# Matrix frames run ahead of row frames 16 to 14, most of the counts product stands between the last row frames, and VectorE makes the evictions into the ring's pad

## The chip, the cores and the metric

One NeuronCore of a Trainium2 chip. The metric is the device time of one execution in microseconds (us). TensorE (PE) multiplies into PSUM; VectorE (DVE), ScalarE (ACT) and GpSimd (POOL) do the rest; SyncE (SP) only issues DMAs. The engines run on their own and wait for each other by semaphores. PEld is TensorE's loading of weights.

## The reference, cut to what matters

A graph of 3125 nodes with 64 features and 103125 edges (src, dst, one of 16 types, a weight) goes through four layers, each followed by a residual and a layer norm.

```
# L0, relational: edge e carries feat[src] @ weight[type], summed by dst
msg = msg + h_src * mask[:, None] @ weight[r];  out = segment_sum(msg, dst)
x = _layernorm(x + L0)
# L1, mean of neighbours: agg = segment_sum(x[src], dst) / max(deg, 1); concat(agg, x) @ W.T + b
x = _layernorm(x + L1)
# L2: segment_sum(x[src] * edge_weight, dst)
x = _layernorm(x + L2)
# L3: four more weighted sums (spmm), |differences| of them, a 64-wide fc, a PReLU
x = _layernorm(x + L3)
```

## The kernel before

The kernel never sums edges one by one. It builds two dense 3125 x 3125 matrices in DRAM, `counts_t` (edges between two nodes) and `weights_t` (their summed weights), and then does L1, L2 and L3 as six products of the node features with these matrices.

**Building.** The 103125 edges are 806 tiles of 128, sorted by dst; 4 tiles are a frame (202 frames), 7 frames a block (29 blocks). A Fori loop of 14 iterations, of two blocks each, and a tail of 6 frames go over them. A frame is used twice. As a *matrix frame* (`frame_sums`): VectorE compares an iota with the edges' source offsets (`sel_f`, L905) and with their keys (`key_b`, L908); ScalarE multiplies the keys by the weights (`key_w`, L661) and casts `sel_f` to bf16 (`sel_b`, L665); TensorE clears two PSUM banks (`zero`, L1175) and adds 4 + 4 products (L1204). The result covers 20 destination nodes of both matrices. It goes to `stage`, a ring of two 125-node halves with a pad of 20 columns at either end: VectorE adds the first node (`first_node`, L877), then ScalarE copies the other 19 to the place in the ring (L648) and a second time to the pad (L649), which holds what ran past the ring's end. PSUM has room for two frames. As a *row frame* (`frame_rows`): GpSimd gathers the 512 rows of `rel_rows` (x times the 16 relation matrices, made in the prologue) with 4 indirect DMAs (L571) into `gathered`, which holds two blocks; VectorE builds the destination selector `dsel` (L915), TensorE sums by dst (L1214). Once per block VectorE takes the sum out (`block_out`, L882 to L885), TensorE shifts it (L1186) and VectorE adds it to `acc` (`block_add`, L891).

Each engine's order within a frame is written out: VectorE sel, key, first node of the frame before, dsel; ScalarE key_w, sel_b, evictions of the frame before; TensorE clear, sums, rows. VectorE and ScalarE read `tab_q`, `tab_q2` and `tab_need` per frame by register loads (`range_of`, L415), two each. SyncE waits for each block of 125 nodes to be finished, stores it with 10 DMAs (L467) and waits for them to land. A second path (`If flag > 0`) is for inputs whose edges don't fit the frames; it is not taken here.

**After the building.** norm 0 gives `x1` (L1012 to L1023); x1 is transposed (L1095) and multiplied by `wb_t` (L1267, "own"). Then the counts product: `counts_t` is read back in 45 slices (9 column groups x 5 groups `cg` of 5 node chunks, 937.5 KB each, 312.5 KB in the last column group) through a ring of 5 slots (L499), each with 5 matmuls (L1280); ScalarE copies each group to `y_t` (L683), and L1291 turns `y_t` to nodes. Five products with `weights_t` follow; the first of them also loads 15 slices that stay resident (L508). The ring of slots, `x1t` and `stage` lie in the same memory, so loads begin when the last block is stored.

**Prologue.** SyncE's queue issues the loads of x, src, type, weight and of 12 small weights, then 13 stores of `rel_rows` (L456). VectorE computes the keys (L743 to L754), copies some of the `y` units out of PSUM (L760) and makes the tables (L785 to L860).

## Time and profile before

| | us |
|---|---|
| device time, median of 3 runs | 1713.93 (1710.1 to 1722.79) |
| profiled execution, device time | 1713.2 |
| its span, first to last instruction | 1711.4 |
| PE busy in the span | 1398.8 (82%) |
| ACT busy | 861.7 (50%) |
| POOL busy | 775.5 (45%) |
| DVE busy | 738.6 (43%) |

The loop and its tail take the span from 78 to 1088 us, the counts product ends at 1223 us, the five weighted products at 1659 us. In the rows below, times are us from the span's start; "idle before" names what ended an engine's wait, where "issue" is a wait for nothing that the profile shows. A line is that of the kernel above. SPq, DVEq and so on are the engines' sequencers.

### The profile page before, as it was taken

The numbers are of one execution on the slowest core, as the hardware profiler recorded it, in microseconds if no ns is written. First come the engines' busy times: TensorE is split into PE (matmuls) and PEld (weight loads), VectorE is DVE, ScalarE is ACT, GpSimd is POOL, SyncE is SP. The second block draws the span as 40 slices with busy tenths as digits, with TensorE's granted clock in tenths as the row PEclk, the third lists the DMA queues.
The fourth block names the chain that finished last, engine by engine and source line by source line (L and its number), as shares of the span: only waits on it lengthen the run. The fifth ranks groups of instructions, "written<-read, shape, count | busy, mean of one in ns | idle before, by whom it ended". The sixth has DMA issues, their size and how long they took to land.

```text
span 1711.4 us, 28809 instructions
## 1 busy us (share of the span) xinstructions
PE 1398.8 (82%) x7998; PEld 948.2 (55%) x7999; DVE 738.6 (43%) x2909; ACT 861.7 (50%) x1568; POOL 775.5 (45%) x830
## 2 busy tenths in 40 slices
PE   6597968887868889696888878679699799999994
PEld 2275646665647667574666656523335355545464
DVE  3675657765747665574665757300200200000024
ACT  4386868876868777795887969400000100000002
POOL 1477777777777777777777777000000000000000
PEclk9697989989889887896988989689899899999996
DMA  8427759877676666675688759789997778788840
GB/s 241 154 44 108 110 81 127 129 110 109 97 107 101 103 102 101 103 117 87 102 122 115 110 89 133 97 360 421 394 419 304 284 289 337 288 337 313 331 190 19
DMA packets 236033, 307.41 MB, mean 180 GB/s; under 512 B 189606, under 2 KB 192890, under 8 KB 235866
## 3 DMA queue, kind: packets, MB, share of 16 engines
q1 hardware_dynamic: 207170, 278.54, 62.9%
q0 software_dynamic: 25792, 26.46, 9.0%
q10 hardware_dynamic: 2904, 0.94, 0.3%
q14 instruction: 154, 1.26, 0.3%
q8 instruction: 13, 0.21, 0.0%
HBM read 211.95 MB, written 93.91 MB: 179 GB/s over the span
## 4 chain that ended last, share of the span: by engine, by line
PE 33%; DVE 17%; DMA 16%; issue 12%; ACT 7%; DVEq 7%; SPq 3%; ACTq 3%; POOL 2%
PE ps L1280 17%; PE ps L1204 10%; DMA body<-weights_t 7%; DVEq L415 6%; DVE body L905 5%; DMA body<-counts_t 4%; DVE body L908 4%; ACT body L661 3%; DVE body L915 3%; ACTq L415 2%; SPq L467 2%; POOL body L571 2%; DMA body<-rel_rows,body 2%; ACT body L649 2%; PE ps L1291 2%
## 5 line engine op out<-in xcount | busy, mean ns | idle before, releaser
L571 POOL DMA_INDIRECT body<-rel_rows,body x806 | 769.5, 955 | 245.9 <-issue 241.0
L1204 PE MATMUL ps<-body 128*128 128x175 f32 (+5 forms) x2418 | 518.1, 370 | 171.5 <-ACT body L661 171.4
L1204 PEld LDWEIGHTS ps<-body 128*128 128x128 f32 (+1 forms) x2418 | 390.9, 177 | 333.4 <-ACT body L661 251.7
L1280 PE MATMUL ps<-body 128*64 128x375 f32 (+1 forms) x2700 | 455.3, 464 | 53.0 <-DVE body L1023 23.5
L661 ACT ACTIVATE body<-body 128x175 f32<-128x175 bf16 (+3 forms) x808 | 328.0, 478 | 215.1 <-DVE body L908 195.0
L1280 PEld LDWEIGHTS ps<-body 128*64 128x64 f32 x2700 | 213.0, 136 | 291.3 <-issue 172.9
L905 DVE TENSOR_SCALAR body<-body 128x128 f32<-128x128 f32 x808 | 184.1, 306 | 231.5 <-issue 224.2
L683 ACT COPY y_t<-ps 128x375 f32<-128x375 f32 (+2 forms) x54 | 24.2, 449 | 487.4 <-PE ps L1280 487.4
L908 DVE TENSOR_SCALAR body<-body 128x175 bf16<-128x175 f32 (+3 forms) x808 | 236.8, 354 | 0.0
L1214 PE MATMUL ps<-body 128*128 128x65 f32 x1612 | 217.4, 281 | 15.7 <-DMA body<-rel_rows,body 15.7
L1214 PEld LDWEIGHTS ps<-body 128*128 128x128 f32 x1612 | 212.6, 204 | 21.0 <-issue 15.6
L648 ACT COPY body<-ps 128x950 f32 x203 | 197.3, 972 | 20.5 <-DVE body L877 18.5
L649 ACT COPY body<-ps 128x950 f32 x203 | 197.1, 971 | 0.0
L915 DVE TENSOR_SCALAR body<-body 128x128 f32<-128x128 f32 x808 | 179.9, 300 | 0.0
L1065 DVE COPY body<-ps 128x1024 f32<-128x1024 f32 x4 | 4.9, 1224 | 309.1 <-PE ps L1280 309.1
L1175 PE MATMUL ps<-body 1*128 1x500 bf16 x407 | 124.6, 387 | 7.5 <-DVEq L865 7.5
L665 ACT CAST body<-body 128x512 bf16<-128x512 f32 x202 | 122.0, 604 | 0.0
L877 DVE TENSOR_TENSOR body<-body,ps 128x50 f32 x203 | 49.4, 243 | 150.2 <-PE ps L1204 136.9
L1042 DVE TENSOR_TENSOR x<-ps,rdeg 128x1600 f32<-128x1600 f32 x1 | 1.8, 1825 | 106.3 <-PE ps L1291 106.3
L1048 DVE TENSOR_TENSOR x<-ps,body 128x1600 f32<-128x1600 f32 x1 | 1.8, 1825 | 91.0 <-PE ps L1291 91.0
L1175 PEld LDWEIGHTS ps<-body 1*128 1x128 bf16 x407 | 22.6, 94 | 22.6 <-issue 8.3
L1115 PE MATMUL ps<-rel_sb,body 64*128 64x512 f32 x100 | 28.2, 676 | 6.7 <-DVE body L760 6.5
(166 smaller groups left out, 434.1 us busy)
## 6 DMA issues: line engine op xcount, KB each, us to landing
body<-weights_t SPq DMA_DIRECT2D x140, 937.5 KB, 8.5
weights_t<-body SPq DMA_DIRECT2D x120, 312.5 KB
counts_t<-body SPq DMA_DIRECT2D x120, 312.5 KB
body<-counts_t SPq DMA_DIRECT2D x40, 937.5 KB, 9.1
body<-rel_rows,body POOLq DMA_INDIRECT x806
rel_rows<-body SPq DMA_DIRECT2D x12, 1024.0 KB, 8.0
body<-weights_t_last SPq DMA_DIRECT2D x25, 312.5 KB, 4.8
weights_t_last<-body SPq DMA_DIRECT2D x5, 312.5 KB
```

The source lines that it names most:

```text
L415: return eng.value_load(table[0:1, bass.ds(n, 1)], min_val=least, max_val=most)
L571: pool.indirect_dma_start(out=gathered[:, b % 2, G * k + s, 0:F], out_offset=None, in_=y_dram[:, :], in_offset=bass.IndirectOffsetOnAxis(a ...
L648: act.copy(stage[:, :, :, bass.ds(q + 1, FW - 1)], frame)
L649: act.copy(stage[:, :, :, bass.ds(q2 + 1, FW - 1)], frame).then_inc(evicted, 1)
L661: last = act.activation(key_w[:, b, KO[s]:KO[s] + KW[s]], key_b[:, b, KO[s]:KO[s] + KW[s]], ACT.Copy, scale=e_stage[:, half, G * k + s, 2:3])
L905: last = v.tensor_scalar(sel_f[:, b, s, :], iota_f[:, 0:P], e_stage[:, half, G * k + s, 0:1], None, ALU.is_equal)
L908: last = v.tensor_scalar(key_b[:, b, KO[s]:KO[s] + KW[s]], iota_f[:, CH * SUB[s][0]:CH * SUB[s][1]], e_stage[:, half, G * k + s, 1:2], Non ...
L915: last = v.tensor_scalar(dsel[:, b, s, :], iota_f[:, 0:P], e_stage[:, half, G * k + s, 3:4], None, ALU.is_equal)
L1175: return pe.matmul(ps[:, bank, 0:width], zero_row[0:1, 0:P], zero_row[0:1, 0:width], start=True, stop=False, skip_group_check=True)
L1204: last = pe.matmul(ps[:, 2 * b + m, CH * SUB[s][0]:CH * SUB[s][1]], sel[:, b, s, :], key[:, b, KO[s]:KO[s] + KW[s]], start=False, stop=(s ...
L1214: last = pe.matmul(ps[:, 6 + half, 0:D1], dsel[:, b, s, :], gathered[:, half, G * k + s, :], start=(k == 0 and s == 0), stop=(last_one and ...
L1280: last = pe.matmul(o, x[:, c, :], m[:, 0:blocks, ci, :], start=(c < 2), stop=(c >= CH - 2))
```

## The change

1. **16 to 14.** The loop has 12 iterations (`LOOPS`) of 16 matrix frames and 14 row frames: step j does matrix frame j of its half (`SF = 8`) and row frame j-1 (none at j = 0). A tail does the last 10 matrix frames with 7 row frames (`AHEAD`). 27 row frames (blocks 25 to 28, from `MID`) are left for after the last matrix frame. Edge data are staged apart for the two kinds (`e_stage`, `d_stage`).
2. **Counts product between row frames.** norm 0 and "own" are done for the first 20 chunks (`FIRST_C`) after 2 and 4 of these row frames; then the 36 slices with cg 0 to 3 (`FIRST_ORDER`) are multiplied, one or two ahead of each of the other 23 row frames. norm 1 then does chunks 20 to 24, and the 9 slices with cg 4 follow, their sums added to `y_t` by VectorE.
3. **Evictions.** ScalarE copies only to the ring; VectorE copies to the pad, behind the first node's add.
4. **Registers.** The three tables are one (`tab_frame`), read once per frame by VectorE and by ScalarE and split by register arithmetic.
5. **No clearing.** The first matmul of each bank starts the sum (`start=(s == 0)`); `zero` is called no more in the loop.
6. **Prologue.** dst and type change queues (SP and ACT); the 12 small loads go to GpSimd's queue; fewer `y` units for VectorE (4, not 7); edge transposes and the two `bound` matmuls stand between the y units.

```diff
+SF = 8
+LOOPS = 12
+SUMS = 2 * SF * LOOPS
+ROWS = 2 * KF * LOOPS
+AHEAD = [0, 1, 1, 0, 1, 1, 0, 1, 1, 1]
+MID = NB - 4
+FIRST_C = 20
-Y_DVE = (5, 8, 11, 14, 17, 20, 23)
+Y_DVE = (11, 14, 17, 20)
...
+        def frame_values(eng, f):
+            packed = eng.value_load(tab_frame[0:1, bass.ds(f, 1)], min_val=512 * 32, max_val=512 * 32 * CH + 512 * 32 * 2)
...
+            for n, (g, cg) in enumerate(FIRST_ORDER):
+                sp.wait_ge(slice_used, n + 1)
...
@@ scalar: put_out
-                act.copy(stage[:, :, :, bass.ds(q + 1, FW - 1)], frame)
-                act.copy(stage[:, :, :, bass.ds(q2 + 1, FW - 1)], frame).then_inc(evicted, 1)
+                act.copy(stage[:, :, :, bass.ds(q + 1, FW - 1)], frame).then_inc(evicted, 1)
@@ vector: first_node
-                v.tensor_tensor(a, a, ps[:, 2 * b:2 * b + 2, 0:CH], ALU.add).then_inc(added, 1)
+                v.tensor_tensor(a, a, ps[:, 2 * b:2 * b + 2, 0:CH], ALU.add)
+                v.tensor_copy(stage[:, :, :, bass.ds(q2 + 1, FW - 1)],
+                              ps[:, 2 * b:2 * b + 2, 0:FC].rearrange("p m (d c) -> p m c d", c=CH)[:, :, :, 1:FW]).then_inc(added, 1)
@@ vector: after the last matrix frame
+            block_rows(MID, (0, 1))
+            norm(0, acc[:, 0:CH, 0:F], x1, x1).then_inc(x1_first, 1)
+            block_rows(MID, range(2, 6))
...
@@ tensor: frame_sums
-                zero(2 * b, FC)
-                zero(2 * b + 1, FC)
...
-                                         start=False, stop=(s == tiles - 1), skip_group_check=True)
+                                         start=(s == 0), stop=(s == tiles - 1), skip_group_check=True)
@@ tensor: the loop
+            with pe.Fori(0, LOOPS) as it:
+                for j in range(2 * SF):
+                    half, k = j // SF, j % SF - 1
+                    frame_sums(2 * SF * it + j, j % 2, G)
+                    if k >= 0:
...
+                        frame_rows(i, half, k, KF * i + k, (KF * half + k) % 2, 16 * G * it + 16 * G, G, k == KF - 1)
@@ tensor: after the last matrix frame
+            for i, (b, k) in enumerate(rest[4:]):
+                for n in range(early * i // len(rest[4:]), early * (i + 1) // len(rest[4:])):
...
+                    slice_sums(n)
+                rows_of(b, k)
```

On VectorE, in the loop, from the last key of one matrix frame to the sel of the next; before:

```order
L908 TENSOR_SCALAR body<-body 128x275
L874 REGISTER_ALU [waits self_ready,blk_free]
L877 ISA [waits evicted,win_done]
L877 TENSOR_TENSOR body<-body,ps 128x50
L915 TENSOR_SCALAR body<-body 128x128 [waits rel_done]
L915 TENSOR_SCALAR body<-body 128x128 x3
L415 ISA
L415 TENSOR_LOAD body
L415 ISA x3
L415 TENSOR_LOAD body
L415 ISA x2
L905 TENSOR_SCALAR body<-body 128x128 [waits win_done]
```

The same place in the changed kernel (L931 is the first node's add, L932 the pad's copy, L964 dsel, L952 sel):

```order
L956 TENSOR_SCALAR body<-body 128x275
L926 REGISTER_ALU
L928 REGISTER_ALU [waits blk_free]
L931 ISA [waits evicted,win_done]
L931 TENSOR_TENSOR body<-body,ps 128x50
L932 ISA
L932 COPY body<-ps 128x50x19
L962 REGISTER_ALU
L964 TENSOR_SCALAR body<-body 128x128 [waits rel_done]
L964 TENSOR_SCALAR body<-body 128x128 x3
L952 TENSOR_SCALAR body<-body 128x128 [waits win_done]
L952 TENSOR_SCALAR body<-body 128x128 x3
```

A 950-element copy has come in behind the add, and the two loads have gone from behind dsel; one load now stands behind sel.

On ScalarE, from the cast of one frame to the first multiplication of the next; before:

```order
L665 CAST body<-body 128x512 [waits self_ready]
L643 REGISTER_ALU
L648 ISA [waits added,evicted]
L648 COPY body<-ps 128x50x19
L649 ISA
L649 COPY body<-ps 128x50x19
L415 ISA
L415 TENSOR_LOAD body
L415 ISA x3
L415 TENSOR_LOAD body
L415 ISA x2
L661 ACTIVATE body<-body 128x175 [waits key_ready]
```

The same place in the changed kernel:

```order
L702 CAST body<-body 128x512 [waits self_ready]
L687 REGISTER_ALU
L692 ISA [waits added,evicted]
L692 COPY body<-ps 128x50x19
L442 ISA
L442 TENSOR_LOAD body
L442 ISA x2
L698 ACTIVATE body<-body 128x175 [waits key_ready]
```

One of the two copies and one of the two loads have gone.

On TensorE, behind the last matrix frame of the changed kernel, where "own" (L1407) ends and slices of the counts product (L1420) stand between row frames (L1339):

```order
L1407 MATMUL ps<-wb_t,body 128x64 [waits x1t_copied]
L1407 MATMUL ps<-wb_t,body 128x64 x19
L1420 MATMUL ps<-body 64x375 [waits slice_landed_0,y_end_set]
L1420 MATMUL ps<-body 64x375 x4
L1339 MATMUL ps<-body 128x65 [waits rows_landed_1_4,dsel_ready]
L1339 MATMUL ps<-body 128x65 x3
L1420 MATMUL ps<-body 64x375 [waits slice_landed_1]
L1420 MATMUL ps<-body 64x375 x4
L1420 MATMUL ps<-body 64x375 [waits slice_landed_2]
L1420 MATMUL ps<-body 64x375 x4
L1339 MATMUL ps<-body 128x65 [waits rows_landed_1_5,dsel_ready]
L1339 MATMUL ps<-body 128x65 x3
```

Before, all slices came behind all row frames; now a row frame waits in TensorE's queue behind the slice ahead of it.

## Rows read from the trace of the kernel before

**Rows 1.** The page's costliest groups: count, busy, mean ns | idle before.

```profile
L571 POOL DMA_INDIRECT body<-rel_rows,body x806 | 769.5, 955 | 245.9 <-issue 241.0
L1214 PE MATMUL ps<-body 128*128 128x65 f32 x1612 | 217.4, 281 | 15.7 <-DMA body<-rel_rows,body 15.7
```

**Rows 2.** Busy by stretch: PE, PEld, DVE, ACT, POOL busy (count), PEclk, DMA share, GB/s.

```profile
730.00:768.00 38.00, 33.81 (x208) 26.54 (x208) 28.24 (x123) 36.08 (x68) 28.86 (x31) 1.00 0.79 121
300.00:1000.00 700.00, 566.63 (x3125) 441.89 (x3125) 430.19 (x1879) 538.64 (x994) 530.26 (x558) 0.88 0.72 108
```

**Rows 3.** Timeline of VectorE: start, duration, line, shape [idle before].

```profile
78.46 1.02 DVE L905 TENSOR_SCALAR body<-body 128x128 f32<-128x128 f32 x4 [2.28 <-issue]
...
655.37 0.88 DVE L905 TENSOR_SCALAR body<-body 128x128 f32<-128x128 f32 x4
...
661.92 1.03 DVE L905 TENSOR_SCALAR body<-body 128x128 f32<-128x128 f32 x4 [0.56 <-issue]
...
730.47 0.88 DVE L905 TENSOR_SCALAR body<-body 128x128 f32<-128x128 f32 x4 [0.62 <-issue]
...
767.66 0.88 DVE L905 TENSOR_SCALAR body<-body 128x128 f32<-128x128 f32 x4 [1.15 <-issue]
...
1053.95 0.88 DVE L905 TENSOR_SCALAR body<-body 128x128 f32<-128x128 f32 x4 [1.22 <-issue]
```

**Rows 4.** One frame's chain through three engines, timeline of all.

```profile
485.68 1.09 DVE L908 TENSOR_SCALAR body<-body 128x175 bf16<-128x175 f32 x4
...
486.80 1.62 ACT L661 ACTIVATE body<-body 128x175 f32<-128x175 bf16 x4
...
488.48 2.24 PE L1204 MATMUL ps<-body 128*128 128x175 f32 x12 [0.20 <-ACT body L661]
```

**Rows 5.** The loop's jump back, timeline of all engines.

```profile
497.04 0.88 DVE L905 TENSOR_SCALAR body<-body 128x128 f32<-128x128 f32 x4 [8.92 <-issue]
...
504.77 1.29 ACT L661 ACTIVATE body<-body 128x225 f32<-128x225 bf16 x3 [5.31 <-issue]
...
506.11 4.22 PE L1204 MATMUL ps<-body 128*128 128x175 f32 x12 [11.93 <-ACT body L661]
```

**Rows 6.** VectorE's copies out of PSUM in the prologue, timeline.

```profile
48.17 1.23 DVE L760 COPY body<-ps 128x1024 f32<-128x1024 f32 x1 [1.54 <-PE ps L1115]
...
54.59 1.03 DVE L776 COPY body<-ps 128x840 f32<-128x840 f32 x1 [5.18 <-PE ps L1152]
```

**Rows 7.** From the last eviction to the first slice, timeline of all engines.

```profile
1087.29 0.98 ACT L649 COPY body<-ps 128x950 f32 x1
...
1103.98 9.40 PE L1267 MATMUL ps<-wb_t,body 64*128 64x64 f32 x50 [0.44 <-ACT body L703]
...
1121.80 8.94 PE L1280 MATMUL ps<-body 128*64 128x375 f32 x40 [8.42 <-DMA body<-counts_t]
```

**Rows 8.** The chain that ended last, in order of time: start, duration, what.

```profile
1157.43 9.08 DMA body<-counts_t
1166.56 2.12 PE ps L1280 x10
...
1223.58 1.84 DVE x L1042
...
1266.51 20.66 DMA body<-weights_t
...
1337.63 59.43 PE ps L1280 x351
```

**Rows 9.** Queues in the prologue and ahead of the second product, timeline.

```profile
17.13 0.58 SPq L441 DMA_DIRECT2D body<-l_w  x1
...
23.98 28.53 SPq L456 DMA_DIRECT2D rel_rows<-body  x13
...
59.07 0.20 POOL L564 MEMSET body<- 128x56 f32 x1 [45.78 <-DMA rel_rows<-body]
...
1214.66 2.40 SPq L508 DMA_DIRECT2D body<-weights_t  x5
```

More of the change, by code:

```diff
@@ L180, in build @@
         blk_row = body.take([P, NB + 1])
-        count_f = body.take([P, TILES])
         counts = body.take([P, 3])
@@ L596, in _ @@
                 pool.sem_inc(pool_passed, 1)
+            for b in range(MID, NB):
+                gather(b)
         @block.scalar
@@ L672, in _, with frame_sums @@
-            with act.Fori(0, LOOPS) as it:
-                step(2 * it, 0, KF)
-                step(2 * it + 1, 1, KF)
-            step(NB - 1, 0, LAST_F)
-            q, q2 = frame_tables(NF - 1)
-            put_out(NF - 1, (NF - 1) % 2, q, q2)
-            act.wait_ge(x_through, 1)
+                act.copy(stage[:, :, :, bass.ds(q + 1, FW - 1)], frame).then_inc(evicted, 1)
+            def frame_sums(f, b, half, s0):
+                q, _, _ = frame_values(act, f)
+                act.wait_ge(key_ready, f + 1)
+                for s in range(G):
+                    last = act.activation(key_w[:, b, KO[s]:KO[s] + KW[s]], key_b[:, b, KO[s]:KO[s] + KW[s]], ACT.Copy,
+                                          scale=e_stage[:, half, s0 + s, 2:3])
+                last.then_inc(keyw_ready, 1)
+                act.wait_ge(self_ready, f + 1)
+                act.copy(sel_b[:, b, :, :], sel_f[:, b, :, :]).then_inc(sel_ready, 1)
+                return q
@@ L680, in sums @@
+            for j in range(NF - SUMS):
+                f = SUMS + j
+                q = frame_sums(f, f % 2, j // SF, G * (j % SF))
+                if j == 3:
+                    at = ST * (2 * LOOPS + 1)
+                    act.copy(e_stage[:, 1, 0:G * NF - at, :], e_all[:, at:G * NF, 0:3]).then_inc(staged, 1)
+                put_out(f - 1, 1 - f % 2, q)
+            q, _, _ = frame_values(act, NF)
+            put_out(NF - 1, (NF - 1) % 2, q)
             def sums(gg, p, g, width=GN):
@@ L910, in step @@
-                    last.then_inc(key_ready, 1)
-                    v.wait_ge(self_ready, f + 1)
-                    first_node(f - 1, 1 - b, q, need)
-                    v.wait_ge(rel_done, f + 1)
-                    for s in range(G):
-                        last = v.tensor_scalar(dsel[:, b, s, :], iota_f[:, 0:P], e_stage[:, half, G * k + s, 3:4], None, ALU.is_equal)
-                    last.then_inc(dsel_ready, 1)
+                    frame_rows(ROWS + k, k % 2, staged_rows(0, k))
                     if k == 1:
-                        block_out(i - 1, 1 - half, i)
+                        block_out(i - 1, 1, i)
@@ new lines, in _ @@
+            v.wait_ge(own_added, 3)
+            v.tensor_tensor(cur[:, 0:FIRST_C, :], ln_c[:, 0:FIRST_C, :], bias.to_broadcast([P, FIRST_C, F]), ALU.add).then_inc(own_read, 1)
+            block_rows(MID, (6,))
+            for b in range(MID + 1, NB):
+                block_rows(b, range(frames_of(b)))
+            block_out(NB - 1, 0, NB, LAST_F)
+            c0 = range_of(v, tab_c0, NB, CH - 1)
+            block_add(NB - 1, c0)
+            v.wait_ge(acc_added, NB + 2)
+            v.wait_ge(own_read, 1)
@@ L1136, in _, with bounds @@
             pe.wait_ge(rel_loaded, 32)
-            for u in range(12):
+            def bounds(k):
+                if k:
+                    pe.wait_ge(bound_copied, k)
+                for a in range(2):
+                    last = pe.matmul(ps[:, 4 + a, 0:TPB // 2], pick[:, k, :], e_dst[:, TPB // 2 * a:TPB // 2 * a + TPB // 2], start=True, stop=True)
+                last.then_inc(bound_put, 1)
+            for u in range(8):
                 y_unit(u)
             edges((0, 1))
-            for u in range(12, 18):
+            for u in range(8, 12):
                 y_unit(u)
             edges((2, 3))
-            for u in range(18, UNITS):
+            for u in range(12, 15):
                 y_unit(u)
@@ new lines, in x1_turned, with own @@
+            def x1_turned(q):
+                if q >= 2:
+                    pe.wait_ge(x1t_copied, q - 1)
+                for c in range(4 * q, min(4 * q + 4, CH)):
+                    last = pe.transpose(ps[0:F, 2 + q % 2, P * (c % 4):P * (c % 4) + P], x1[:, c, :], ident[:, :])
+                last.then_inc(x1t_put, 1)
+            def own(a, b, place):
+                for c in range(a, b):
+                    last = pe.matmul(place(c), x1t[:, c * P:c * P + P], wb_t[:, :], start=True, stop=True)
+                last.then_inc(own_put, 1)
@@ new lines, in _ @@
+            rest = [(b, k) for b in range(MID, NB) for k in range(frames_of(b))]
+            for b, k in rest[0:2]:
+                rows_of(b, k)
+            pe.wait_ge(x1_first, 1)
+            for q in range(FIRST_C // 4):
+                x1_turned(q)
+            for b, k in rest[2:4]:
+                rows_of(b, k)
+            pe.wait_ge(x1t_copied, FIRST_C // 4)
+            own(0, FIRST_C, lambda c: ps[:, (2, 3, 5)[c // 8], F * (c % 8):F * (c % 8) + F])
+            pe.wait_ge(y_end_set, 1)
```

454 lines of the change are left out of this document (277 added, 177 removed).

## Prediction, made before the changed kernel ran

> **What bounds the kernel now.** I read the page's costliest groups, then the busy time by stretch, then the timeline of the loop and the chain from its end. From 78 to 1088 us two things run at one pace. GpSimd issues 806 gathers of 955 ns with 0.3 us between them and waits for almost nothing: 769.5 + 241.0 = 1010.5 us, so 14 row frames (56 gathers) cost 70.2 us [rows 1]. The matrix frames take (1053.95 - 78.46) / 14 = 69.7 us per iteration of 14 [rows 3]. They are not held by the gathers: TensorE waited 15.7 us in all for gathered rows [rows 1], 1.1 us per iteration, so the other engines need 68.6 by themselves. In a stretch with the clock granted in full, 9 frames took 767.66 - 730.47 = 37.2 us, 4.13 each [rows 3], and there ScalarE was busy 36.08 of 38 us, VectorE 28.24, TensorE 33.81 [rows 2]. ScalarE sets the frame. 14 x 4.13 = 57.8; the other 11 are the loop's jump back (VectorE idle 8.9 us, later ScalarE 5.3 [rows 5]) and frames at half clock (1.2 instead of 2.4 GHz), whose sums take 4.22 us instead of 2.24 and which are 661.92 - 655.37 = 6.55 apart [rows 3, 4, 5].
>
> After the last eviction (1088.3) it takes 33.5 us to the first slice (1121.8) [rows 7], then each slice takes (9.08 + 2.12 + 0.2) / 5 = 2.28, set by DMA [rows 8], until 1223.6 [rows 8]: 135.3 us in all.
>
> **The loop.** *ScalarE* loses a 0.98 us copy per frame [rows 7] and a register load. 36.08 / 38 x 4.13 = 3.92 busy per frame becomes about 3.0: it no longer sets the pace. *VectorE* gets a 950-element copy out of PSUM, which before doesn't show on it. Its nearest rows: 840 elements 1.03 us, 1024 elements 1.23 [rows 6]; by these 1.15, of which 0.05 to 0.1 overlaps its neighbours. The bounds are ScalarE's 0.98 for the very same copy and 1.23; I take 1.1. The Trainium skill has a rule against this move: "VectorE: DVE Perf Modes", section on the TRN2 errata, prices a PSUM source at 120 cycles plus one per element at 0.96 GHz, and on ScalarE at 172 plus one at 1.2 GHz; by it 950 elements cost an estimated 1.11 us on VectorE and 0.94 on ScalarE, and the 840-element row agrees (1.00 estimated, 1.03 measured).
>
> VectorE's busy time per frame becomes 28.24 / 38 x 4.13 + 1.1 = 4.17 us [rows 2, 3]. The two register loads that stood exposed behind dsel become one behind sel, with the copy, dsel and sel ahead of it for cover; without that cover it would add some 0.5 us, as idle gaps of 0.6 to 1.15 us ahead of L905 with two loads show [rows 3]. Nor can a frame be shorter for another reason: from its last key (485.68 + 1.09) through ScalarE (starts 486.80) to the end of its sums (488.48 + 2.24 = 490.72) are 3.95 us [rows 4], with the hand-over 4.1, and the first node's add waits for it. So a frame with rows costs 4.2 (before 4.13) and one without rows, where VectorE has only 4.17 - 0.87 of work, still 4.1. **Moving the copy gains nothing**: VectorE takes over ScalarE's place at the same pace.
>
> TensorE loses the clearing, which at half clock is on the path: there I take 0.5 us per frame, for some 2.6 such frames per iteration (a clock of 0.88 [rows 2] is half clock for 24% of 70 us, 16.8 us, by 6.5). At full clock it hides behind the wait for key_w.
>
> An iteration then costs: 68.6 + 2 frames without rows 8.2 + 0.07 x 12 = 0.8 - 1.3 at half clock + 0.9 for more clock dips, as TensorE is idle more (a choice: half a dip of 1.9 us) = **77.2 us** for 16 matrix and 14 row frames. That is over GpSimd's 70.2, so gathers now wait for buffers and cost nothing. Bounds: 73 if the frames without rows cost 3.3 and nothing is added, 86 if the copy costs 1.23, the load is exposed (0.6 x 14 together) and the jumps don't overlap.
>
> **The prologue.** The first y store is issued at 23.98, behind 12 small loads from 17.13 on [rows 9]: 6.8 us that leave this queue; gathers (59.1 before) start as much earlier. VectorE does three y copies of 1.23 us less, and bounds and transposes, which stood behind all y units, come among them. I take 12.5 us off the first sel (78.5 to 66); the bounds are 5 and 17.
>
> **End of the building.** 66 + 12 x 77.2 + 10 frames (7 x 4.2 + 3 x 4.1 = 41.7) + the last frame's way to its eviction, 4.2 + 2 for half clock = **1040**, 48 us before 1088.3.
>
> **From there to the second product.** The last block's store and the first slice take the same 33.5 us; row frames, norm 0 and transposes lie beside them, but the 20 own products (25 took 9.4 us [rows 7]) come behind the copies of x1, which wait for that store: +7. TensorE then has 36 slices (10 alone at 2.12, 11 pairs at 3.4, since 35 slices in a row took 59.43 [rows 8], 4 small ones 2) and 23 row frames of about 1.05 (0.27 x 4): 21 + 37 + 2 + 24 = 84, and 1 to 2 for the half clock at the start. DMA needs 32 x 2.28 + 3 = 76 and some for the gathers. So 33.5 + 7 + 85.5 = 126. Behind the last row frame come one block's shift, norm 1 on 5 chunks and two transposes (about 8 us by the parts of the whole one), 9 slices (18, the last four bound by their loads) and the products of L1291 in front and behind: 31. Together 157 against 135.3: **+22**. These are the same 45 slices; what the order hides is only what GpSimd would have kept waiting, and that is short here. About 5.5 come back: the second product waits for DMA (20.66 us in one piece [rows 8]), its loads began 8.9 us ahead of 1223.58 [rows 8, 9], and would begin some 14.5 ahead. All later work is unchanged.
>
> **Sum.** 1711.4 - 48 + 22 - 5.5 = 1680 for the span; the profiled run was 2 us longer than its span and the median 0.7 longer again: about **1683 us**, -1.8%. Each microsecond in an iteration is worth 12: no gain is left at 79.8 per iteration.
>
> **Rivals.**
> *VectorE becomes a tighter bound* (slower than before). In place of ScalarE at 95% it is at 100% of a frame, so its own jump back (8.9 us) can't be made up, where ScalarE with 5% to spare hardly could either; for it speaks that copy and load are unmeasured, against it that the cover for the load is 2.8 us long. At 82 us per iteration: 1683 + 58 = 1741. It decides from 79.8 on.
> *The clock.* TensorE's busy time per full-clock frame falls from 33.81 / 38 = 89% to some 76%, and 55% in frames without rows. In the rows the half clock comes after TensorE had waited 11.9 us [rows 5]; whether shorter gaps bring it is open. Three more frames per iteration at 5.9 instead of 4.2: +5, so 1743. "TensorE: Matmul & The Clock Gate", Part 1, in the Trainium skill says activity releases the clock and idling throttles it; by it the removed clearing has a price.
> *The savings and the longer tail cancel*: 78.4 to 81 per iteration: 1697 to 1730, no difference. What speaks for it is that ScalarE's saving buys nothing by itself.
> *Faster than I think*: jumps back shorter, frames without rows 3.3: 73 per iteration, 1633. The floor is GpSimd's: its gathers end no sooner than 52 + 1010.5 = 1063, and the last rows, norm 1 and 9 slices follow.
>
> **Chances and range.** Forecast, 75.5 to 78.4 per iteration (1663 to 1697): 0.41. Faster still 0.12. Cancel 0.23. Tighter VectorE 0.16. Clock 0.08. The range 1645 to 1740 leaves out some 0.08 below and 0.1 above; the likeliest case's own range is 1663 to 1697. Faster by over 1% (below 1697) 0.52, within 1% 0.25, slower 0.23; 1% is about what a measurement of this kernel tells from no change.
>
> **What would show it.** Right: first sel at about 66; iterations of 77 us; full-clock frames 4.2 apart; the pad's copy at 1.1 us; VectorE above 90% busy in such a stretch and ScalarE near 70%; GpSimd with waits for row sums; last eviction near 1040; 157 us from there to the end of the counts product. Wrong: iterations of 80 or more, a clock below 0.85 in the loop, gaps between sel and key (the load exposed), slices spaced by rows, or GpSimd still without waits.

## The result, and the profile after

The changed kernel takes 1648.7 us (median of 4 runs, 1636.1 to 1657.9), the one before 1716.8 beside it: ratio 0.960, 95% interval 0.952 to 0.968. The forecast was 1683, in a range of 1645 to 1740; sign and range held, the latter by 4 us, but the gain is 4.0% where 1.8% was forecast. The profiled execution took 1636.1 us, the shortest of the four, with a span of 1634.3. From its page, engine totals and the groups that answer to [rows 1]:

```profile
PE 1261.7 (77%) x7594; PEld 913.9 (56%) x7595; DVE 944.1 (58%) x3124; ACT 701.4 (43%) x1392; POOL 804.3 (49%) x842
...
L604 POOL DMA_INDIRECT body<-rel_rows,body x806 | 792.1, 983 | 245.9 <-issue 240.1
...
L932 DVE COPY body<-ps 128x950 f32 x203 | 231.6, 1141 | 0.0
...
L952 DVE TENSOR_SCALAR body<-body 128x128 f32<-128x128 f32 x808 | 183.2, 302 | 22.2 <-issue 15.3
...
L1339 PE MATMUL ps<-body 128*128 128x65 f32 x1612 | 217.2, 280 | 10.5 <-DMA body<-rel_rows,body 7.0
```

VectorE has taken over the pad's copy at 1.14 us. GpSimd still has hardly a wait but its own 0.3 us between gathers, and the mean gather takes 983 ns where it took 955. The stretch that answers to [rows 2], same columns:

```profile
300.00:1000.00 700.00, 502.71 (x2950) 435.57 (x2950) 607.87 (x2123) 468.87 (x948) 534.80 (x543) 0.91 0.78 114
```

The clock rose from 0.88 to 0.91 and TensorE is less busy. VectorE's timeline at the first sel and at the end of the loop ([rows 3]), then ScalarE's at the last eviction ([rows 7]):

```profile
66.97 1.01 DVE L952 TENSOR_SCALAR body<-body 128x128 f32<-128x128 f32 x4 [0.66 <-DVE body L917]
...
939.69 0.90 DVE L952 TENSOR_SCALAR body<-body 128x128 f32<-128x128 f32 x4
```

```profile
988.04 0.97 ACT L692 COPY body<-ps 128x950 f32 x1 [1.98 <-DVE body L932]
```

Twelve iterations took 939.69 - 66.97 = 872.7, **72.7 us each**; 77.2 was forecast. The last eviction ends at 989.0, 99 before [rows 7]'s. The chain that ended last, at the early slices and behind them:

```profile
1034.69 3.94 PE ps L1420 x10
...
1114.41 2.04 PE ps L1420 x10
1128.37 5.18 PE ps L1420 x20
1134.81 11.53 PE ps L1420 x60
1146.34 3.71 PE ps L1464 x32
1151.28 2.24 PE ps L1464 x18
1153.64 1.84 DVE x L1163
...
1193.83 18.50 DMA body<-weights_t
```

The slices stand among row frames, and the product ends at 1153.6, 164.6 us behind the last eviction (135.3 before). The second product's wait for DMA is 18.5 instead of 20.7. From the product's end to the span's end it takes 480.7; before it was 1711.4 - 1223.6 = 487.8. So the span's 77 us are -99 (building) +29 (the stretch to 1153.6) -7.

### The profile page after: what moved, and what is told of

It reads as the page before. It is cut to its first block, busy times and chain, and to the rows that moved or that the text cites. A ratio compares the mean times of both kernels' runs of the same rounds, so it can differ in the third digit from the quotient of the medians.

```text
span 1634.3 us, 26760 instructions
## 1 busy us (share of the span) xinstructions
PE 1261.7 (77%) x7594; PEld 913.9 (56%) x7595; DVE 944.1 (58%) x3124; ACT 701.4 (43%) x1392; POOL 804.3 (49%) x842
## 4 chain that ended last, share of the span: by engine, by line
PE 44%; DVE 21%; issue 10%; DMA 8%; ACT 7%; DVEq 5%; POOL 3%; SPq 1%; ACTq 1%; POOLq 0%
PE ps L1453 18%; PE ps L1329 14%; ACT body L698 6%; DVE body L956 6%; DMA body<-weights_t 5%; PE ps L1420 5%; DVE body L952 4%; DVE body L964 4%; DVEq L442 3%; POOL body L604 3%; PE ps L1464 2%; PE ps L1339 2%; DVE body L931 1%; PE ps L1227 1%; PE ps L1520 1%
## 5 line engine op out<-in xcount | busy, mean ns | idle before, releaser
L604 POOL DMA_INDIRECT body<-rel_rows,body x806 | 792.1, 983 | 245.9 <-issue 240.1
L1329 PE MATMUL ps<-body 128*128 128x175 f32 (+5 forms) x2418 | 502.3, 363 | 255.1 <-ACT body L698 248.1
L1329 PEld LDWEIGHTS ps<-body 128*128 128x128 f32 (+1 forms) x2418 | 385.4, 175 | 339.4 <-issue 288.5
L1453 PE MATMUL ps<-body 128*64 128x375 f32 (+1 forms) x2250 | 365.5, 463 | 32.4 <-DVE body L1104 23.5
L932 DVE COPY body<-ps 128x950 f32 x203 | 231.6, 1141 | 0.0
L1339 PE MATMUL ps<-body 128*128 128x65 f32 x1612 | 217.2, 280 | 10.5 <-DMA body<-rel_rows,body 7.0
L1339 PEld LDWEIGHTS ps<-body 128*128 128x128 f32 x1612 | 209.6, 202 | 27.6 <-issue 19.2
L964 DVE TENSOR_SCALAR body<-body 128x128 f32<-128x128 f32 x806 | 180.4, 298 | 74.8 <-PE ps L1339 72.9
L692 ACT COPY body<-ps 128x950 f32 x203 | 197.7, 974 | 57.5 <-DVE body L932 57.1
L952 DVE TENSOR_SCALAR body<-body 128x128 f32<-128x128 f32 x808 | 183.2, 302 | 22.2 <-issue 15.3
L729 ACT COPY y_t<-ps 128x375 f32<-128x375 f32 (+1 forms) x45 | 20.2, 449 | 367.6 <-PE ps L1453 367.6
L931 DVE TENSOR_TENSOR body<-body,ps 128x50 f32 x203 | 49.2, 242 | 94.4 <-PE ps L1329 92.6
L1420 PE MATMUL ps<-body 128*64 128x375 f32 (+1 forms) x450 | 81.3, 475 | 0.2 <-issue 0.2
L1420 PEld LDWEIGHTS ps<-body 128*64 128x64 f32 x450 | 33.8, 138 | 33.5 <-issue 29.5
L756 ACT COPY y_t<-ps 128x375 f32<-128x375 f32 (+1 forms) x9 | 4.0, 449 | 94.0 <-PE ps L1420 94.0
L739 ACT ACTIVATE body<-body 128x768 f32<-128x768 f32 (+3 forms) x9 | 7.2, 796 | 59.3 <-DVE body L1096 59.0
```

The lines of the kernel that those rows point to most:

```text
L604: pool.indirect_dma_start(out=gathered[:, b % 2, G * k + s, 0:F], out_offset=None, in_=y_dram[:, :], in_offset=bass.IndirectOffsetOnAxis(a ...
L692: act.copy(stage[:, :, :, bass.ds(q + 1, FW - 1)], frame).then_inc(evicted, 1)
L932: v.tensor_copy(stage[:, :, :, bass.ds(q2 + 1, FW - 1)], ps[:, 2 * b:2 * b + 2, 0:FC].rearrange("p m (d c) -> p m c d", c=CH)[:, :, :, 1:F ...
L952: last = v.tensor_scalar(sel_f[:, b, s, :], iota_f[:, 0:P], e_stage[:, half, s0 + s, 0:1], None, ALU.is_equal)
L964: last = v.tensor_scalar(dsel[:, b, s, :], iota_f[:, 0:P], to(s), None, ALU.is_equal)
L1329: last = pe.matmul(ps[:, 2 * b + m, CH * SUB[s][0]:CH * SUB[s][1]], sel[:, b, s, :], key[:, b, KO[s]:KO[s] + KW[s]], start=(s == 0), stop= ...
```

## The experiments

A kernel marked *one gather* makes only the first of a frame's four gathers, so three quarters of its gathered rows are stale. GpSimd then can't set the pace, and what is left is the pace of the other engines. "Pace" is the time from the first sel to the sel that follows the loop, divided by its iterations (14 with 14 matrix and 14 row frames, or 12 with 16 and 14), from VectorE's timeline as above. It comes from one profiled execution of each kernel. Two kernels with the same loop, a_act2 and a_act2_rowsfirst, differ by 0.6 us in it, so a difference of that size shows nothing.

| kernel | matrix:row frames | gathers | pace, us | time, us; ratio [interval] |
|---|---|---|---|---|
| before | 14:14 | all | 69.7 | 1716.8 |
| b_gather1: before | 14:14 | one | 69.8 | 1711.3 |
| b_nozero_g1: no clearing | 14:14 | one | 67.5 | 1668.7 |
| b_table_g1: packed table | 14:14 | one | **62.5** | 1604.1 |
| b_move_g1: two loads, moved | 14:14 | one | 65.3 | 1639.0 |
| b_pad_g1: pad copy on VectorE | 14:14 | one | **76.2** | 1802.8 |
| b_tn_g1: table, no clearing | 14:14 | one | 61.7 | 1587.1 |
| b_small_g1: all three | 14:14 | one | 67.1 | 1673.6 |
| b_table: packed table | 14:14 | all | 70.5 | 1733.3; 1.008 [1.005, 1.010] |
| b_small: all three | 14:14 | all | 71.7 | 1734.3; 1.010 [1.006, 1.015] |
| changed kernel | 16:14 | all | 72.7 | 1648.7; 0.960 [0.952, 0.968] |
| a_gather1 | 16:14 | one | 72.5 | 1635.7 |
| a_three: its table undone | 16:14 | all | **79.4** | 1710.8; 0.990 [0.982, 0.998] |
| a_unroll2: half the jumps | 16:14 | all | 73.6 | 1640.8; 0.953 [0.948, 0.958] |
| a_act2: copies on ScalarE | 16:14 | all | 72.0 | **1621.4; 0.944 [0.941, 0.948]** |
| a_act2_g1 | 16:14 | one | 69.6 | 1587.8 |
| a_act2_zero: and clearing | 16:14 | all | 71.7 | 1624.1; 0.948 [0.944, 0.952] |
| a_act2_rowsfirst | 16:14 | all | 72.6 | 1684.2; 0.976 [0.971, 0.982] |

One-gather kernels ran once each. The other times are medians, and their ratios are to the kernel before on the same chip, where it took 1714 to 1727 us.

### Are gathers what holds the building? (b_gather1, a_gather1)

```diff
-                    for s in range(tiles_of(b, k)):
+                    for s in range(1):
```

> The kernel before, but only the first of each frame's four gathers is made (202 instead of 806), and row frames wait for that one; the sums over the relation rows are therefore made of stale rows, all other work is as before. My prediction holds that the other engines need 68.6 us per iteration of 14 frames by themselves: then an iteration falls from 69.7 to about 68.6 and the time by 15 to 25 us (the last two frames' wait for rows goes too). Rival (the gathers held the building in ways the waits don't show, and compute alone is far faster): 64 us or less per iteration, 80 us or more off.

> The changed kernel with only the first of each frame's four gathers (stale rows are summed). The changed kernel takes 72.7 us per iteration of 16 matrix and 14 row frames, its gathers 56 x 1.28 = 71.8. If the other engines set the 72.7, it stays at 72 to 73 and the time falls by under 10 us; if the gathers set it, it falls to 70 or less, and the time by 30 us or more.

Neither pace moves (69.7 to 69.8, 72.7 to 72.5). The building is held by the other engines before and after, as the prediction said for before, though the 1.1 us per iteration that it counted as waits for gathers did not come off, nor the 15 to 25 us that were expected of b_gather1 (it took 6 off). The prediction said also that gathers would wait after the change. They don't: they stand just under the pace, 56 x (0.983 + 0.300) = 71.8 against 72.5.

### The small parts without the new order (b_small, b_small_g1, b_nozero_g1)

b_small is the kernel before with the packed table, the pad copy on VectorE and no clearing, in the old order. b_nozero_g1 leaves out the clearing alone:

```diff
-                zero(2 * b, FC)
-                zero(2 * b + 1, FC)
-                                         start=False, stop=(s == tiles - 1), skip_group_check=True)
+                                         start=(s == 0), stop=(s == tiles - 1), skip_group_check=True)
```

> The kernel before with the small parts of the change alone: pad copies by VectorE, one table, no clearing; order of frames (14 to 14), prologue and counts product as before. Theory 1 (the small parts shorten the jump back, from some 10 us to 4, by fewer instruction loads; frames stay at 4.1 to 4.2): the gathers, 56 x 1.25 = 70.2 us, now bound an iteration, so it stays near 70 and the time moves by under 1%, while instruction loads per iteration fall from 10 or 11 to about 6. Theory 2 (the jumps are cheaper because of the new loop's shape, not the small parts): instruction loads stay at 10 or 11, and VectorE's waits of 8 to 10 us at the jump stay.

> b_small (pad copies by VectorE, one table, no clearing, 14 to 14) with only the first of each frame's four gathers; stale rows are summed. b_small took 71.7 us per iteration, its 56 gathers of 978 + 300 ns 71.6. Theory A (the small parts shorten the compute of an iteration by 3 to 4 us, which slower gathers hide in b_small): 65 to 66.5 us per iteration, the time near 1655. Theory B (the small parts gain nothing, the new order of frames does): 69 to 71 us, the time near 1710.

> The kernel before without the clearing of the banks, and with only the first of each frame's four gathers (b_gather1, the same with clearing, took 69.8 us per iteration at half clock for 26% of the loop). If the clearing only stood in the way at half clock: 68 to 68.8 us per iteration, the half clock's share near 26%. If it kept the clock up: a share of 32% or more and no gain. If it set more than that: under 67.

All three together gain 2.7 us of pace (69.8 to 67.1), yet with all gathers the kernel is 1% slower. Both one-gather paces fall between the ranges of their two theories. TensorE's row products of b_small, in the busy groups of its building:

```profile
L1217 PE MATMUL ps<-body 128*128 128x65 f32 x1600 | 226.2, 289 | 54.6 <-DMA body<-rel_rows,body 54.3
```

They wait 54 us for gathers (15.7 in [rows 1]), and a gather takes 978 ns: 56 x 1.278 = 71.6, the pace. In the old order the small parts have nothing to give once all gathers are made.

### Which part did it (b_table_g1, b_pad_g1, b_tn_g1, b_move_g1)

b_pad_g1 takes the pad's copy from ScalarE. VectorE then needs the place in the pad too, so the edit also puts a third register load ahead of sel and takes one off ScalarE:

```diff
-                act.copy(stage[:, :, :, bass.ds(q2 + 1, FW - 1)], frame).then_inc(evicted, 1)
...
+                v.tensor_copy(stage[:, :, :, bass.ds(q2 + 1, FW - 1)],
+                              ps[:, 2 * b:2 * b + 2, 0:FC].rearrange("p m (d c) -> p m c d", c=CH)[:, :, :, 1:FW]).then_inc(added, 1)
...
+                    q2 = range_of(v, tab_q2, f, FW)
```

b_table_g1 packs the three tables and loads one value behind sel; b_move_g1 keeps the two loads and moves them there:

```diff
-                    q = range_of(v, tab_q, f, FW + RING - 1)
-                    need = range_of(v, tab_need, f, CH + 2, 1)
...
                     last.then_inc(self_ready, 1)
+                    q = range_of(v, tab_q, f, FW + RING - 1)
+                    need = range_of(v, tab_need, f, CH + 2, 1)
```

> The kernel before, with only the one packed table in place of three (one register load per frame on ScalarE, and on VectorE, in place of two) and only the first of four gathers per frame (stale rows otherwise). The same edit of gathers alone gave 69.77 per iteration; all small parts together gave 67.09, the missing clearing alone 67.49. Theory (parts add up): 69.3 to 69.9, since the pad and the table together had 0.4 to give. Rival (the register loads were the exposed part): 68.5 or less. Instruction loads per iteration should stay near 10 if they come from the clearing or the pad, and fall if they come from the table.

> The kernel before, with only the pad copies given to VectorE, and only the first of four gathers per frame (stale rows otherwise). Against 69.77 per iteration of the same gather edit alone: if the copy only changes hands, as I predicted (a frame of 4.2 in place of 4.13), +0.7 to +1.5: 70.5 to 71.3. If the shorter evictions on ScalarE release PSUM sooner and jumps are made up faster, it gains: 68.5 to 69.5. Loads of instructions per iteration: the kernels with the copy on VectorE had 5.3 to 5.7, those with both on ScalarE 9.9 to 10.3, so about 5.5 here if the copy's place decides that.

> The kernel before with its two register loads kept as two but moved from ahead of sel to behind it, where the one packed load stands after the change, and only the first of four gathers (stale rows otherwise). Reference 69.77 per iteration; the packed table gave 62.49. If the place of the load is what counts (hidden behind sel's 0.9 us instead of standing between dsel and sel): 62 to 64.5. If the number counts: 67 to 69. Instruction loads per iteration stay near 9.9 if the packed table's fewer instructions lowered them.

> The kernel before with the packed table and without the clearing, both copies still ScalarE's, only the first of four gathers (stale rows otherwise). If savings add: 62.49 - 2.3 = 60.2 per iteration. If they hide one another (ScalarE, at 3.9 a frame, is then the only bound): 61.5 to 62.5. With b_small_g1 (67.09: the same and the pad copy on VectorE) it prices the move of the copy: +4.6 to +6.9 per iteration of 14 frames; with a_act2_g1 (69.58, 16 frames) two frames without rows: +7.1 to +9.4.

This was the surprise of the study: the table alone takes 7.3 us off the pace, and the copy with its third load adds 6.4, where I had expected 0.4 and about 1. The 6.4 are not the copy's alone, as the share of VectorE's queue in the chain that ended last shows: it is 7% in b_gather1 and 11% in b_pad_g1:

```profile
PE 36%; DVE 21%; DMA 12%; issue 12%; DVEq 11%; ACT 6%; SPq 1%; ACTq 0%
```

The copy by itself is priced by b_tn_g1 and b_small_g1, which differ in it and in VectorE's wait for its own sel ahead of the add, gone in the latter: 67.1 - 61.7 = 5.4. Of the table's 7.3, 4.5 are the place of VectorE's loads; the other 2.8 came with the packing (b_move_g1 falls between its two ranges). The parts then add: 69.8 - 7.3 (table) - 0.8 (clearing, once the table is in; 2.3 without it) + 5.4 (pad copy) = 67.1. Of these the 0.8 is hardly more than two like loops differ by.

What a load costs can be read in the source view of its helper's line (count: shortest/median/longest ns). Of the kernel before, then of the changed one:

```profile
L415 DVEq FUSED_REGOPS  x842: 57/190/200, 77.2 to 1086.4; - x169
...
L415 DVEq TENSOR_LOAD <-body x436: 298/308/1093, 76.6 to 1086.1; - x146
```

```profile
L442 DVEq FUSED_REGOPS  x395: 57/190/206, 67.1 to 983.5; - x198
...
L442 DVEq TENSOR_LOAD <-body x203: 300/309/993, 67.2 to 983.1; - x102
```

DVEq is VectorE's instruction queue, whose work is not counted as busy. A load takes 0.31 us there and its register arithmetic up to 0.19. Two a frame stood between dsel and the next sel; they are the short idle times with the name "issue" of [rows 3]. From the pages of b_gather1 and b_table_g1, the groups of sel:

```profile
L905 DVE TENSOR_SCALAR body<-body 128x128 f32<-128x128 f32 x808 | 178.2, 290 | 248.7 <-issue 234.2
```

```profile
L910 DVE TENSOR_SCALAR body<-body 128x128 f32<-128x128 f32 x808 | 184.1, 295 | 98.1 <-issue 91.2
```

Sorted by length in the timelines, the idle times of under 3 us are some 146 us in b_gather1 and 3 us in b_table_g1. Those of over 3 us, where the loop jumps back, stay as they are (104 and 95 us). So the packed table removes just the gaps that the loads made. Three rows of b_table_g1's timeline show a frame without one (dsel, sel, key):

```profile
740.29 0.86 DVE L921 TENSOR_SCALAR body<-body 128x128 f32<-128x128 f32 x4
741.07 0.95 DVE L910 TENSOR_SCALAR body<-body 128x128 f32<-128x128 f32 x4
741.93 1.09 DVE L914 TENSOR_SCALAR body<-body 128x175 bf16<-128x175 f32 x4
```

From the page of b_move_g1, the groups of key and sel:

```profile
L908 DVE TENSOR_SCALAR body<-body 128x175 bf16<-128x175 f32 (+3 forms) x808 | 222.6, 339 | 63.3 <-issue 62.4
...
L903 DVE TENSOR_SCALAR body<-body 128x128 f32<-128x128 f32 x808 | 186.9, 305 | 82.0 <-issue 82.0
```

So with two loads 62 us of idle stand ahead of key, where b_table_g1 has 8: sel's 0.9 us cover one load and not two. ScalarE keeps its two loads in b_move_g1 as well, so the 2.8 hold both. They may hold a third thing, which no run separates: the fetches of instructions by DMA, counted over the loop, are 139 in b_gather1 and b_move_g1 and 72 in b_table_g1. Alone they don't set the pace, as b_pad_g1, the slowest of these, has 73.

### The table in both orders, all gathers (b_table, a_three)

a_three is the changed kernel with three tables and three loads on VectorE at the same place (the kernel before has two there, but it doesn't need the place in the pad on VectorE):

```diff
+            q = range_of(eng, tab_q, f, FW + RING - 1)
+            if eng is nc.scalar:
+                return q, None, None
+            return q, range_of(eng, tab_q2, f, FW), range_of(eng, tab_need, f, CH + 2, 1)
```

> The kernel before with the packed table alone (one register load behind sel in place of two ahead of it; one instead of two on ScalarE) and all gathers. Without three quarters of the gathers this edit took the iteration from 69.77 to 62.49. Theory (GpSimd's gathers are the next bound, 56 x (0.955 to 0.983 + 0.300) = 70.3 to 71.8 per iteration of 14): nothing of it is seen in the time: iteration 70 to 72, TensorE's waits for gathered rows rise from 15.7 us to over 60, time 1705 to 1735. Rival (the gathers merely follow): iteration 62 to 66 and about 1640.

> The changed kernel with the packed table undone alone: VectorE loads three values per frame from three tables, at the same place behind sel, ScalarE one. If the loads are covered by sel there (0.9 us) or only partly, and the one load was what I left out: each further load costs some 0.3 to 0.6 us of VectorE's frame, 16 x 0.6 to 1.2 = 10 to 19 per iteration, less what was waiting anyway: iteration 78 to 88, 1710 to 1830 us. If the table was worth little in this order, as I predicted when I costed it at nothing: 72.5 to 74 and 1645 to 1670.

Both came out as the theory said. From the pages, the chain that ended last by engine and by line: the kernel before, then a_three, the changed kernel, and b_table.

```profile
PE 33%; DVE 17%; DMA 16%; issue 12%; ACT 7%; DVEq 7%; SPq 3%; ACTq 3%; POOL 2%
```

```profile
PE 45%; DVE 19%; DVEq 10%; issue 10%; ACT 7%; DMA 6%; SPq 1%; ACTq 1%
```

```profile
PE 44%; DVE 21%; issue 10%; DMA 8%; ACT 7%; DVEq 5%; POOL 3%; SPq 1%; ACTq 1%; POOLq 0%
```

```profile
PE 33%; POOL 21%; DMA 20%; issue 12%; DVE 6%; ACT 4%; SPq 1%; ACTq 1%; DVEq 1%; POOLq 0%
```

Before, 7% of the span, some 120 us, are VectorE's queue. The three loads of a_three make it 10%, and 6.7 us more per iteration. By the ratios (0.990 and 0.960), some 3 of the 4% that the whole change gains go with the table. In b_table the queue's share is 1% and GpSimd's 21%, from 2%: the table is worth nothing there, since gathers take over as the bound. The page of b_table shows them and the wait:

```profile
L578 POOL DMA_INDIRECT body<-rel_rows,body x806 | 784.5, 973 | 245.9 <-issue 239.8
...
L1219 PE MATMUL ps<-body 128*128 128x65 f32 x1612 | 231.1, 292 | 100.9 <-DMA body<-rel_rows,body 91.5
```

So without the new order the table gives nothing (1.008), and without the table the rest of the change gives 1% (0.990, with three loads); together they give 4%. The table brings the pace down to that of GpSimd, and the order puts 16 matrix frames in place of 14 on the same 56 gathers. What the order gives with the old tables and both copies on ScalarE was not run.

### The copy's place (a_act2, a_act2_g1, a_act2_zero)

The changed kernel with the pad's copy back on ScalarE:

```diff
+                act.copy(stage[:, :, :, bass.ds(q2 + 1, FW - 1)], frame).then_inc(evicted, 1)
...
-                v.tensor_copy(stage[:, :, :, bass.ds(q2 + 1, FW - 1)],
-                              ps[:, 2 * b:2 * b + 2, 0:FC].rearrange("p m (d c) -> p m c d", c=CH)[:, :, :, 1:FW]).then_inc(added, 1)
```

> The changed kernel with ScalarE making both copies again, as before the change. By my prediction the move of the copy gains nothing (a frame is 4.1 to 4.2 either way): the time within 1% of the changed kernel's, ratio to before 0.95 to 0.97, an iteration of 72 to 73.5 us; gathers back at some 955 ns. If the move is what made the changed kernel faster than I said: 76 us or more per iteration, 40 us or more slower than the changed kernel, ratio 0.98 or above.

> The kernel with the 16:14 order in which ScalarE makes both ring copies again (1621.4, 72.04 per iteration of 16 matrix frames), with only the first of a frame's four gathers made (the other rows are stale). Theory, gather-bound: its 72.0 is GpSimd's 56 gathers of 0.983 + 0.300 us (71.8), and the matrix frames by themselves need less: 68 to 70.5 per iteration, TensorE's waits for gathered rows fall from 92 us in the loop to under 15, and the span falls only a little, as the end of the counts product has its own bound. Rival, compute-bound: 71.5 or more per iteration with the same edit, and the 92 us were only slack that moved elsewhere.

> The changed kernel with both copies on ScalarE and with the clearing of the banks: of the change there remain the order of frames, the counts product's place, the one table and the prologue. If the clearing costs only at half clock, it adds 1.3 us per iteration or 16 us to a_act2. If the order of frames alone makes the gain: no difference to a_act2. If clearing and ScalarE's copies together bring the old jump and frames back: 76 us or more per iteration, ratio 0.98 or above.

a_act2 is the best version, 5.6% faster than before, and its interval lies clear of the changed kernel's. It was expected within 1% of the changed kernel's time and came 1.7% below. Its waits between 60 and 960 us:

```profile
PE ps L1338 <- DMA body<-rel_rows,body: 92.1, 45, 5.9
```

It is held by gathers (56 x 1.283 = 71.8 against 72.0), and without them it needs 69.6. The move of the copy thus costs 72.5 - 69.6 = 2.9 us of pace, most of it hidden under GpSimd in the loop. In the ten matrix frames behind the loop, from its end (931.63) to the last sel, a_act2 takes 33.9 us and the changed kernel 980.95 - 939.69 = 41.3. Not all of these 7.4 us are the copy's: the granted clock was 1.00 from 931 to 974 us in a_act2 and 0.84 from 939 to 990 in the changed kernel, and the one-gather kernels, at 0.99 and 0.93, take 34.4 and 36.8. The clearing changes nothing that can be told where gathers bound (a_act2_zero); as the table is in it too, this doesn't show that the order alone makes the gain.

### The interleaved product (a_act2_rowsfirst)

```diff
-            for i, (b, k) in enumerate(rest[4:]):
-                for n in range(early * i // len(rest[4:]), early * (i + 1) // len(rest[4:])):
...
+            for b, k in rest[4:]:
                 rows_of(b, k)
             block_turn(NB - 1)
+            for n in range(early):
```

> The same kernel (both copies on ScalarE, 16:14 order), but TensorE does the 23 remaining row frames first and only then the first 36 slices of the counts product. The loop is untouched (72 per iteration). If interleaving is worth what its DMA cover suggests (slices come 2.28 apart by their loads, the row frames wait for gathers until about 1063 to 1090), the tail grows by 25 to 45 us: about 1650 to 1665. If, as I wrote in the prediction, the order hides only what GpSimd would have kept waiting, and that is short, it costs under 10 us: about 1621 to 1631.

The loop is the same to 0.6 us. The chain of a_act2_rowsfirst, then one row of a_act2's at the same point of the program:

```profile
1087.11 2.59 DMA body<-rel_rows,body
1092.81 4.53 PE ps L1419 x20
1097.36 6.94 DMA body<-counts_t
...
1195.35 1.83 DVE x L1162
```

```profile
1136.77 1.84 DVE x L1162
```

TensorE waits for the last gathers until 1090, and only then do slices drain at the pace of their loads. The product ends 58.6 us later, 7 of which come from the building; interleaving is worth about 52, more than either theory's time allowed (1684 where 1650 to 1665 or 1621 to 1631 was expected).

### Fewer jumps (a_unroll2)

```diff
-            with act.Fori(0, LOOPS) as it:
+            with act.Fori(0, LOOPS // 2) as jt:
+                for u in range(2):
+                    it = 2 * jt + u
```

and so on VectorE and TensorE.

> The changed kernel with two iterations in one loop body (6 instead of 12 jumps back), nothing else. If a jump costs about 4 us, 6 fewer save up to 24 us, but the gathers allow only 72.7 - 71.8 = 0.9 us per iteration: 10 us off, 1640. If jumps cost nothing any more in the changed kernel: no difference. If the longer body makes instruction loads dearer: slower by 10 us or more.

Half the jumps gave no difference that can be told from the changed kernel's: the intervals overlap, and the pace is 0.8 higher. The median is near the 1640 that was expected of saved jumps, but the pace did not fall, so this doesn't confirm it. It fits jumps that cost little by now, as the next section shows.

## Why the prediction was right and wrong

**Right.** Other engines and not gathers held the building before (b_gather1: 69.8; predicted 69.7 with gathers and 68.6 without). Frames at the full clock 4.2 apart: from 589.71 to 639.58 us twelve distances from sel to sel are 4.16 each, and from 590 to 640, at a clock of 1.00, VectorE was busy 95% and ScalarE 74% (above 90 and near 70). First sel at 67.0 (66). Pad copy 1.14 us (1.1). Here the Trainium skill ("VectorE: DVE Perf Modes", TRN2 errata), by which 950 elements were an estimated 1.11, agrees with the trace. From the loop's end to the last eviction's 49.3 (41.7 + 6.2 = 47.9). From last eviction to the end of the counts product 165 (157). Given back later 7.1 (5.5), of which the second product's shorter wait for DMA is 2.2. The clock got better, not worse, where the sum had 0.9 us for a worse one.

**The step that failed** is the pace, 77.2 forecast and 72.7 measured: 4.5 x 12 = 54 us. Of these 34 show as the gap between 1683 and 1649, since the stretch behind is 8 longer and the profiled run was some 12 below the median. Two things in the sum were wrong: what it carried over for the jump, and the prices of the loads, put at nothing, and of the copy.

*The jump.* The prediction split the old pace into 57.8 for frames and some 11 for the jump back and half clock, and kept the latter, but for 1.3 less and 0.9 more. In the changed kernel it is 72.7 - 16 x 4.16 = 6.2. The means over all iterations, from one sel to the next, show where it went:

| kernel | across the jump and the two distances behind it, us | the other distances, each |
|---|---|---|
| before | 21.6 | 4.37 |
| b_gather1 | 21.9 | 4.35 |
| b_table_g1 | 19.8 | 3.88 |
| b_tn_g1 | 19.3 | 3.86 |
| b_small_g1 | 18.3 | 4.44 |
| a_gather1 | 15.6 | 4.38 |
| changed kernel | 15.6 | 4.39 |

A frame away from the jump costs what it did before; the three distances at the jump are 6.0 shorter. The sel before the jump and the one behind it, in the kernel before and then in the changed one:

```profile
699.09 0.88 DVE L905 TENSOR_SCALAR body<-body 128x128 f32<-128x128 f32 x4
712.64 0.98 DVE L905 TENSOR_SCALAR body<-body 128x128 f32<-128x128 f32 x4 [9.39 <-issue]
```

```profile
568.72 0.87 DVE L952 TENSOR_SCALAR body<-body 128x128 f32<-128x128 f32 x4
575.10 1.06 DVE L952 TENSOR_SCALAR body<-body 128x128 f32<-128x128 f32 x4 [2.35 <-PE ps L1329]
```

Idle times of over 3 us ahead of sel are 16 in b_gather1, 13 in b_table_g1, 7 in b_small_g1 and one in the changed kernel. Why they go stays open. Each part takes some of it (2.1 the table, 0.5 the clearing, 1.0 the copy, 2.7 the new order), and the fetches of instructions don't order the kernels: 5.1 per iteration in b_table_g1 (19.8) and 5.2 in b_pad_g1 (22.2), but 9.9 in a_act2_g1 (18.5).

*Term by term*, with the measured ones from the one-gather kernels. This splits the same pace by parts of the change, so what each did at the jump is in its line:

| term | forecast | measured |
|---|---|---|
| start | 68.6 | 69.8 |
| loads on VectorE | 0 | -7.3 |
| pad copy on VectorE | +0.8 | +5.4 |
| clearing | -1.3 | -0.8 |
| clock | +0.9 | (in the others) |
| two frames without rows | +8.2 | +5.4 |
| sum | 77.2 | 72.5 |

I wrote that the two loads "that stood exposed behind dsel become one behind sel", and gave that no price, because ScalarE, 95% busy, "sets the frame". It doesn't alone: a frame is a chain (sel and key on VectorE, key_w on ScalarE, sums on TensorE, the first node's add on VectorE), and the late sel was in it. The idle 0.6 to 1.15 us a frame of [rows 3] is 8 to 16 an iteration; 7.3 came off with the table, 5.2 of them away from the jump. "**Moving the copy gains nothing**" failed the other way: it costs 5.4. VectorE has it between the node's add and dsel, ahead of the next sel, which is my reading of why; no run puts it elsewhere. Away from the jump the two nearly cancel (4.35 to 3.86 by table and clearing, to 4.44 by the copy), so that a frame came out at the forecast price is luck.

Two more matrix frames add 5.4 here and 69.6 - 61.7 = 7.9 with the copy on ScalarE. In the first case the distances away from the jump add up to 8.1 more, which is the 8.2 of the sum, and those at the jump to 2.7 less; in the second they are 8.6 and 0.8.

**Rivals.** *Faster than I think* (73 an iteration, by shorter jumps and frames without rows at 3.3), to which I gave 0.12, is what came, in both its parts: the jump as above, and 3.4 and 3.6 us from the sel of a frame without rows to the next. What it lacked is the loads and the copy. *VectorE tighter* is refuted for the changed kernel, and is what a_three shows: 79.4 and 0.990, beside the 79.8 that I had named as the point where nothing is gained. *The savings cancel* is refuted by the interval (0.952 to 0.968). *The clock* is refuted by 0.91. That **gathers would wait** and cost nothing was wrong, being built on 77.2: they are 0.7 under the pace and are the next bound. GpSimd without waits was one of the signs of being wrong, and it came. And "what the order hides is only what GpSimd would have kept waiting, and that is short" was wrong by its second half: 52 us.

## What to carry to other kernels

Price an engine's register loads as work in its queue: the busy shares leave them out, but the chain of waits has them as a line of its own (7% here), and the source view of the helper has their length. Measure the distance across a loop's jump apart from the others before carrying it over: here it changed by 6 us of 70 while the frames stayed. An engine that is 95% busy needn't be the only one that sets a cycle; follow one item through all engines and ask which delay moves it, whoever is busiest. When two parts each lift a different bound, one alone can measure as nothing: take the next bound away (here three gathers of four) to see what a part is worth beneath it, and judge it with the bound in place.

## What the hardware showed unexpectedly

A register load from SBUF takes 0.31 us in VectorE's queue, at times 1.1. The Trainium skill ("Runtime: NRT & Kernel Launch", Instruction fetch mechanics) gives some 0.2 us per register for loads from HBM. These come from SBUF, and for them the trace's longer time decides.

The mean gather takes longer in every variant that makes all of them: 955 ns before, 972 to 983 elsewhere, in b_table too, which leaves VectorE less busy. That is 1 to 1.6 us per iteration. The median is 944 or 945 ns in all of them, so the difference lies in a few long gathers (up to 2.4 us); what sets it stays open.

The granted clock did not follow TensorE's busy share. Windows from 300 to 1000 us, of a_three and then of b_table:

```profile
300.00:1000.00 700.00, 498.62 (x2760) 430.38 (x2759) 559.62 (x1979) 434.19 (x882) 503.06 (x516) 0.87 0.76 104
```

```profile
300.00:1000.00 700.00, 573.73 (x3084) 444.94 (x3085) 416.95 (x1848) 527.14 (x976) 532.68 (x550) 0.86 0.77 105
```

The changed kernel had TensorE busy 502.7 of 700 us at 0.91, a_three 498.6 at 0.87, b_table 573.7 at 0.86, and the kernel before 566.6 at 0.88 [rows 2]. A busier TensorE didn't get more of the clock; what decides it stays open.
